# First pass of a two-hop graph layer: one 16-bit row of bucket numbers, 22 chunks a register load, both source one-hots made per chunk

## What was changed

Three rows in SBUF, the bucket number plus one as 16-bit words, the adjacency offset and the sum offset as 32-bit words, become one 16-bit row that holds the bucket number plus two. TensorE reads 22 words of it every 22 chunks instead of 8 words of each row every 8 chunks, and works out both offsets from the word by register arithmetic. With plus two, the two banks of sums change places, and the first clears are ordered anew. On VectorE `near` and `near_w` were made for two chunks at a time, the second as a product of the first with broadcast weights; now each chunk has three operations with per-partition operands, and no wait of VectorE for itself between them.

```diff
+TURNS = 22
...
-        chunk_sb = sb("chunk_sb", [65, NCH], I32)
-        chunk_turn, chunk_adj, chunk_sum = [chunk_sb[32 * k:32 * k + 1, :] for k in range(3)]
-        chunk_turn = chunk_turn.bitcast(U16)[:, 0:NCH]
+        chunk_turn = sb("chunk_turn", [1, NCH], U16)[:, :]
...
-        eoff = chunk_sb[0:1, 0:TT]
+        eoff = sb("eoff", [1, TT], I32)
...
-                nc.tensor.matmul(ps[0:65, 7, 0:NCH], ones[0:NK, 0:65], below_t, start=True, stop=True).then_inc(small_mm_out, 1)
+                nc.tensor.matmul(ps[0:1, 7, 0:NCH], ones[0:NK, 0:1], below_t, start=True, stop=True).then_inc(small_mm_out, 1)
...
                 for q in range(NCH):
-                    if q % 8 == 0:
-                        turn, adj_at, sum_at = [in_registers(ON_PE, row, q, 8, most, least) for row, most, least in
-                                                ((chunk_turn, NK, 1), (chunk_adj, SPLIT, 0), (chunk_sum, 512, 0))]
+                    if q % TURNS == 0:
+                        turns_of = in_registers(ON_PE, chunk_turn, q, TURNS, NK + 1, 2)
+                    turn = turns_of[q % TURNS]
+                    adj_at, sum_at = (turn & 1) * SPLIT, (turn & 2) * 256
                     g = q % NROW
                     pe.wait_ge(row_gathered[g], 16 * (q // NROW + 1))
                     pe.wait_ge(chunk_onehot, q + 1)
-                    pe.wait_ge(bucket_cleared, turn[q % 8])
-                    nc.tensor.matmul(flat[:, SUM_AT:][:, bass.ds(sum_at[q % 8], C)], near_w[:, q % NOH, :], rows[:, g, :],
+                    pe.wait_ge(bucket_cleared, turn)
+                    nc.tensor.matmul(flat[:, SUM_AT:][:, bass.ds(sum_at, C)], near_w[:, q % NOH, :], rows[:, g, :],
                                      start=False, stop=True, skip_group_check=True)
                     for at in range(0, SPLIT, 512):
-                        nc.tensor.matmul(flat[:, at:][:, bass.ds(adj_at[q % 8], 512)], near[:, q % NOH, :],
+                        nc.tensor.matmul(flat[:, at:][:, bass.ds(adj_at, 512)], near[:, q % NOH, :],
                                          far[:, q % NOC, at:at + 512], start=False, stop=True, skip_group_check=True)
-                    last = nc.tensor.matmul(flat[:, SUM_AT + C:][:, bass.ds(sum_at[q % 8], TAIL)], near[:, q % NOH, :],
+                    last = nc.tensor.matmul(flat[:, SUM_AT + C:][:, bass.ds(sum_at, TAIL)], near[:, q % NOH, :],
                                             far[:, q % NOC, SPLIT:WIDE], start=False, stop=True, skip_group_check=True)
...
                 act.wait_ge(sort_ready, 1)
                 for k in range(2):
-                    clear_bank_group(SUM_AT + 512 * k, C + TAIL)
+                    sums_clear = clear_bank_group(SUM_AT + 512 * k, C + TAIL)
+                sums_clear.then_inc(bucket_cleared, 1)
+                for k in range(2):
                     clear_bank_group(SPLIT * k, SPLIT).then_inc(bucket_cleared, 1)
...
-                        sum_at = SUM_AT + 512 * (s % 2)
+                        sum_at = SUM_AT + 512 * ((s + 1) % 2)
...
-                for k, row in enumerate((chunk_turn, chunk_adj, chunk_sum)):
-                    got = ps[32 * k:32 * k + 1, 7, 0:NCH]
-                    ch(V.tensor_scalar(row, got, float(NK - 1), 1.0 if k == 0 else 0.0, ALU.min, ALU.add), wait=(k == 2))
-                ch(V.tensor_scalar(chunk_adj, chunk_adj, 1, None, ALU.bitwise_and), wait=False)
-                ch(V.tensor_scalar(chunk_sum, chunk_sum, 2, 8, ALU.bitwise_and, ALU.logical_shift_left))
-                ch(V.tensor_scalar(chunk_adj, chunk_adj, float(SPLIT), None, ALU.mult))
+                ch(V.tensor_scalar(chunk_turn, ps[0:1, 7, 0:NCH], float(NK - 1), 2.0, ALU.min, ALU.add))
...
-            def pair(words, q):
-                return words[:, q:q + 2].rearrange("p (g a) -> p g a", a=1).to_broadcast([P, 2, P])
-
             for q in range(NCH):
                 if q >= NOC:
                     dve.wait_ge(chunk_mm, 1 + q - NOC + 1)
-                if q % 2 == 0:
-                    g = q % NOH
-                    ch(V.tensor_tensor(near[:, g:g + 2, :], iota_h[:, 0:P].rearrange("p (a n) -> p a n", a=1).to_broadcast([P, 2, P]),
-                                       pair(low_s, q), ALU.is_equal), wait=False)
-                    V.tensor_scalar(far[:, q % NOC, :], iota_h[:, :], rel_s[:, q:q + 1], None, ALU.is_equal)
-                    ch.sync()
-                    V.tensor_tensor(near_w[:, g:g + 2, :], near[:, g:g + 2, :], pair(wgt_s, q), ALU.mult).then_inc(chunk_onehot, 1)
-                else:
-                    V.tensor_scalar(far[:, q % NOC, :], iota_h[:, :], rel_s[:, q:q + 1], None, ALU.is_equal).then_inc(chunk_onehot, 1)
+                V.tensor_scalar(near_w[:, q % NOH, :], iota_f[:, :], low_s[:, q:q + 1], wgt_s[:, q:q + 1], ALU.is_equal, ALU.mult)
+                V.tensor_scalar(near[:, q % NOH, :], iota_h[:, 0:P], low_s[:, q:q + 1], None, ALU.is_equal)
+                V.tensor_scalar(far[:, q % NOC, :], iota_h[:, :], rel_s[:, q:q + 1], None, ALU.is_equal).then_inc(chunk_onehot, 1)
```

## The computation

```python
def gnn0(x, weight, edge_val, edge_row, edge_col):      # (weight, edge_weight, src, dst)
    support = x @ weight
    msgs = support[edge_col] * edge_val[:, None]
    out = segment_sum(msgs, edge_row, num_segments=3125)
    return relu(out)

def gnn1(x, edge_index, W, b):                          # two hops over edges and self-loops
    ...
    deg = segment_sum(ones_like(col), col)
    dinv = where(deg > 0, rsqrt(deg), 0)
    norm = dinv[row] * dinv[col]
    for _ in range(2):
        h = segment_sum(h[row] * norm[:, None], col)
    return log_softmax(h @ W.T + b, axis=1)

x = x + gnn0(layernorm(x), L0_gnn_weight, edge_weight, src, dst)
x = x + ffn0(layernorm(x))     # 8 experts, the top 2
x = x + gnn1(layernorm(x), stack([src, dst]), L1_gnn_W, L1_gnn_b)
x = x + ffn1(layernorm(x))     # 8 experts, the top 2
```

## The kernel as it stood

| | |
|---|---|
| time before, median of 3 runs (lowest to highest) | 2918.67 us (2917.39 to 2918.83) |
| profiled execution: its time, its span | 2919.98 us, 2918.2 us |
| busy in the whole span | PE 2291.6, DVE 1255.9, ACT 859.7, POOL 897.8 us |
| the stretch 481 to 1209 us, almost all of the first pass | 728.0 us |
| busy in that stretch | PE 609.7, DVE 403.9, ACT 163.8, POOL 462.0 us |
| share of TensorE's full clock granted in that stretch | 0.88 |

### Its profile

How to read it: one execution, slowest core, us unless ns; L and a number is a source line. 1 busy time by engine, 2 the same in 40 slices (tenths; PEclk the granted TensorE clock), 3 DMA queues, 4 the chain that set the end, 5 groups by cost and what they waited for, 6 DMA issues and landing times.

```text
span 2918.2 us, 39392 instructions
## 1 busy us (share of the span) xinstructions
PE 2291.6 (79%) x10668; PEld 1596.5 (55%) x10669; DVE 1255.9 (43%) x3231; ACT 859.7 (29%) x1842; POOL 897.8 (31%) x1015
## 2 busy tenths in 40 slices
PE   4749935888888888448999998089999999469970
PEld 3625512444444444246777775078888888446650
DVE  8999934555555555553233322410000003542223
ACT  2539931222222222012222222032222223324430
POOL 0037776666666666201111111600000000012226
PEclk9969977888888888759999999599999999579995
DMA  5500002334343334510011101421222114112224
GB/s 181 162 1 1 1 1 79 108 105 115 101 112 105 110 106 108 85 50 29 29 31 31 31 31 57 132 91 68 79 78 82 68 34 147 59 34 61 61 59 123
DMA packets 150239, 214.63 MB, mean 74 GB/s; under 512 B 33581, under 2 KB 121463, under 8 KB 146820
## 3 DMA queue, kind: packets, MB, share of 16 engines
q0 software_dynamic: 37408, 86.91, 11.6%
q1 hardware_dynamic: 99172, 109.73, 11.4%
q10 hardware_dynamic: 13568, 16.76, 1.8%
HBM read 163.79 MB, written 49.53 MB: 73 GB/s over the span
## 4 chain that ended last, share of the span: by engine, by line
PE 67%; DVE 13%; POOL 8%; issue 7%; DMA 3%; ACT 1%; POOLq 0%; DVEq 0%; SPq 0%; ACTq 0%
PE ps L739 19%; PE ps L722 11%; PE ps L719 9%; PE ps L769 9%; PE ps L790 9%; POOL sorted_t L544 5%; PE ps L774 4%; PE ps L760 2%; POOL A L581 2%; PE ps L615 2%; DVE X L1125 2%; DMA A<-y_t,istage 1%; DVE S L1071 1%; DVE X L1251 1%; PE ps L753 1%
## 5 line engine op out<-in xcount | busy, mean ns | idle before, releaser
L530 POOL DMA_INDIRECT X<-support_t,idx_s x440 | 477.1, 1084 | 266.8 <-PE ps L724 138.3
L719 PE MATMUL ps<-X,S 128*128 128x256 f32 x880 | 342.5, 475 | 193.7 <-DMA X<-support_t,idx_s 73.7
L722 PE MATMUL ps<-X 128*128 128x512 bf16 x1320 | 405.1, 421 | 0.0
L739 PE MATMUL ps<-A,W 128*128 128x256 f32 x1250 | 271.4, 380 | 87.4 <-DVE A L1088 87.4
L739 PEld LDWEIGHTS ps<-A,W 128*128 128x128 f32 x1250 | 238.5, 191 | 120.3 <-DVE A L1088 87.8
L719 PEld LDWEIGHTS ps<-X,S 128*128 128x128 f32 x880 | 151.3, 215 | 266.1 <-issue 228.2
L517 POOL COPY istage<-token_of 128x2 int32 (+1 forms) x56 | 10.5, 187 | 922.4 <-DVE token_of L1372 805.9
L790 PE MATMUL ps<-W,A 128*128 x1120 | 273.8, 387 | 1.9 <-ACT A L972 1.1
L739 PE MATMUL ps<-W 128*128 128x256 f32 x1250 | 270.1, 379 | 0.9 <-DVE W L1264 0.9
L769 PE MATMUL ps<-W,A 128*128 x896 | 267.8, 451 | 0.6 <-ACT A L965 0.6
L1048 ACT ACTIVATE W<-W 128x1280 f32<-128x1280 uint16 (+1 forms) x130 | 148.2, 1216 | 374.4 <-PE ps L739 374.4
(11 more groups left out here) (244 smaller groups left out, 2760.6 us busy)
## 6 DMA issues: line engine op xcount, KB each, us to landing
W<-adj_t SPq DMA_DIRECT2D x24, 1600.0 KB, 6.6
y_t<-A SPq DMA_DIRECT2D x112, 128.0 KB, 1.7
A<-in_L_ffn_w_dram ACTq DMA_DIRECT2D x16, 640.0 KB
adj_t<-S SPq DMA_DIRECT2D x25, 384.0 KB, 3.1
adj_t<-X SPq DMA_DIRECT2D x25, 384.0 KB, 2.9
W<-in_L_ffn_W_dram SPq DMA_DIRECT2D x16, 512.0 KB, 9.5
X<-support_t,idx_s POOLq DMA_INDIRECT x440, 3.0
xn_t<-A SPq DMA_DIRECT2D x26, 256.0 KB, 2.2
```

The lines of the kernel that those rows point to most:

```text
L530: pool.indirect_dma_start(rows[:, g, :], None, support_t, bass.IndirectOffsetOnAxis(ap=idx_s[:, q:q + 1], axis=0)).then_inc(row_gathered[g ...
L719: nc.tensor.matmul(flat[:, SUM_AT:][:, bass.ds(sum_at[q % 8], C)], near_w[:, q % NOH, :], rows[:, g, :], start=False, stop=True, skip_grou ...
L722: nc.tensor.matmul(flat[:, at:][:, bass.ds(adj_at[q % 8], 512)], near[:, q % NOH, :], far[:, q % NOC, at:at + 512], start=False, stop=True ...
L739: last = nc.tensor.matmul(ps[:, t % 4, 0:C], adj[k % 2][:, s, tt * P:(tt + 1) * P], u[:, s, :], start=(s == 0), stop=(s == NB - 1))
```

## Expected

The prediction took TensorE's queue to bound the first pass. It summed 23 us of idle time and 38 us of slower clock saved, less 5 us taken back, to -56 us: 2862 us, range 2825 to 2900.

## Measured

The kernel now needs 2.8% less time.

The changed kernel takes 2837.01 us (median of 4 runs, 2834.57 to 2840.68) against 2918.03 us before (2916.83 to 2918.83): 0.9724 of it, with a 95% interval of 0.9707 to 0.9741. That is 81 us less. The profiled execution has a span of 2833.8 us, 84.4 less than before, and nearly all of it lies in the first pass.

The account below looks back on a forecast made before the run.

Parts of the forecast that it names:

- What bounds the pass: First pass: TensorE's queue bounds it, 1.19 us a chunk plus stops filled by register loads, though the row names VectorE.
- The length of a long load: TensorE's new register load: twenty-two 16-bit words at about 0.265 us a word would take 5.8 us.
- The length of a stop: TensorE between batches: 5.8 us load, less 2 us overlapped, plus 0.4 us of restart, some 4.2 us.
- The sum of 84 us for the new stops: First pass: 20 stops of some 4.2 us each, 84 us in all against 107 before.
- the added register arithmetic hides behind matmuls: TensorE's queue: working out offsets in registers would be hidden behind matmuls; no separate cost given.
- The idle time saved: TensorE's stops in the first pass: 84 us against 107, so 23 us saved.
- The clock's share: Chunks at lower clock after TensorE's stops: cost 46 us against 84, so 38 us saved.
- The price of a longer stop: Slower clock after each longer TensorE stop: say 2.3 us, against about 1.5 us each before.
- The 5 us taken back: First pass: 5 us off the gain, as TensorE may catch up with gathers and bucket clears may show.
- The way to a slower end: 22-word load costs more than linearly or overlaps nothing: 20 stops of 7 us, about 2930 us; chance of slower 0.08.
- Why the words are slow: Register loads: the long load must be the 16-bit one, at about 0.265 us a word.

## Looking back

### Why the prediction was right, and where its sizes were off

The main cause of the 81 us is that TensorE spends less time waiting for words to come into its registers, and less at the lower clock behind those waits. Idle time at the head of a chunk fell from 120 to 88 us and the time lost to the lower clock from about 98 to 50 us, in a pass that went from 742 to 662 us; 4 us more came from an earlier start. The point forecast was 2862 us and the range 2825 to 2900, so the direction and the mechanism held and the gain was too small by 25 us. What made the waits shorter in sum is one row of words in place of three, and not the longer batch: with one row and still 8 words a load the kernel took 2772.5 us, 146 less than before, and 22 words a load gave 64 of them back.

- **What bounds the pass.** The prediction said TensorE's queue, at 1.19 us a chunk plus stops in which registers are loaded, although the profile names VectorE for most of the idle time. This holds. With the old paired one-hots put back into the changed kernel it took 2841.9 us against 2837.0, within the uncertainty. With only the new one-hots put into the kernel before it took 2937.2 us, 19 us more than the 2918.7 beside it, and VectorE's 64 us in the idle row shrank to 6 while the row's sum grew from 120 to 131. In the trace of the kernel before, the chunk behind each of the 54 stops starts 0.27 us after the end of a load.
- **The length of a long load.** The forecast was 5.8 us for 22 words of 16 bits, at 0.265 us a word. The median was 5.31 and the shortest 5.19; with 8 words instead of 22 in the changed kernel the shortest was 1.92, so a word costs (5.19 - 1.92) / 14 = 0.23 us. Close.
- **The length of a stop.** 5.8 less 2 us hidden plus 0.4 of restart was to be 4.2 us. Measured were 4.0 to 5.0 us, 85 us for the 19 stops in the pass. The load was shorter than thought, but only about 1.4 us of it were hidden, where the old loads hid 1.9. The sum of 84 us for the new stops came true by luck: the shorter load, the smaller hidden part and one stop fewer cancelled. That the added register arithmetic hides behind matmuls was wrong in part. With the paired one-hots in both kernels, TensorE's queue took 0.91 us instead of 0.70 from its last wait to the load, the hidden part fell from 1.94 to 1.51 us, and the next chunk started 0.37 us after the load instead of 0.27; the new one-hots took the last 0.1 us of the hidden part.
- **The idle time saved**, forecast as 23 us, was 32. The mis-sized side is the one before: 107 us is the idle row's 120 less the 13 it puts down to ScalarE, and those 13 were load stops too, five of 2.4 to 2.8 us, behind which the next chunk started 0.27 us after a load as behind the rest. Against that, 88 us of idle time were left and not 84. The typical old stop was not 1.9 us either: 22 of the 54 were 2.35 us or longer, because single loads among them were.
- **The clock's share**, forecast as 84 going to 46 us, went from about 98 to 50, so 48 saved and not 38. The 84 came from a stretch that lacks the first chunks: 432 of the 440 ran in it, so its excess was 94 us, and the whole pass has 98. The price of a longer stop, guessed at 2.3 us, is 50 / 19, about 2.6 us; but with fewer stops the whole was still smaller.
- **The 5 us taken back** for gathers and bucket clears were hardly spent: TensorE waited 2 to 3 us for gathers, and the 4.5 us named after bucket clears were a load stop. The earlier start of the pass, 4 us, was not in the sum. It belongs to the shorter table work, since the kernel with the change but the old one-hots starts the pass at 461.9 us, and the old tables with the new one-hots at 464.8.
- **The way to a slower end** was that 22 words cost more than in proportion, or hide nothing, for about 2930 us. Neither happened. Its own terms, 20 stops of 7 us against 107 us at an unchanged low clock, give 33 us more and so some 2952 us. Yet the thought had something in it. Long loads are dear: with 8 words instead of 22, and otherwise the changed kernel, the time was 2772.5 us, 64 us better. Going from 8 words to 22 gave part of the gain back, since the cost goes by the word and longer stops hide a smaller share and are followed by half clock. The 54 stops of 0.7 to 1.8 us with 8 words left the clock at 1.00 (490 to 1050 us).
- **Why the words are slow.** The prediction laid it to their 16 bits. With 32-bit words, 22 a load, half of the loads took 1.85 us or somewhat more and half still 5.2 or more, by where in the row they began; with 20 words, each load at a multiple of 80 bytes, all took about 1.36 us, and with 8, at multiples of 32 bytes, 0.59 us, where eight 16-bit words took 1.92. So width and start both count.

What stays open is how the gain divides between the dropped rows and the one-hots with 8 words a load, since one row with the old one-hots was not run at 8 words. Whether the 22 words would have paid with three rows wasn't tried either, nor the new order of the clears by itself; no stop in either trace ends with a clear.

### What to carry to other kernels

An idle time that ends, each time by the same short interval, behind a register load of the same engine (0.27 us here, at 54 stops of 54) belongs to the load, whatever engine the wait is put down to; look at the engine's queue, and put back one part alone before blaming another engine. Cut the words first: one row in place of three took 146 us off with batches of 8, and no longer batch paid here. Weigh a batch of loads by words times the price of a word, against what the queued work can hide, rather than by how many loads there are: short loads more often cost this kernel 59 us of idle time at full clock, long ones 88 us and half clock behind them. Once the loads are hidden, the next limit, here the gathers at about 1.31 us each (575 us for 440), takes over at once, and a better load is worth nothing more.

### What the runs showed of the hardware

A load of 16-bit words into TensorE's registers took 1.92 us for 8 words and 5.19 for 22, about 0.23 us a word. ScalarE's ten 16-bit words took 2.3 to 3.1 us, medians 2.7 to 2.8, a similar rate. 32-bit words from a start at a multiple of 32 or 80 bytes took 0.59 us for 8 and 1.36 for 20, 0.77 us for 12 words more; 22 of them took at least 1.85 us from an even multiple of 88 bytes and at least 5.2 us from an odd one. These fit a reading in groups of four, each as dear as a single slow word, with the two words left over of 22 read singly; this grouping is an inference from five numbers and not shown. It doesn't explain the kernel before, where the second row's eight 32-bit words took 0.59 us and the third row's, from the same offsets, 0.76.

The Trainium skill, "DMA: Bandwidth & Descriptors", section "Latency and other measured facts", gives about 600 ns as the floor of a `tensor_load`. Eight aligned 32-bit words come out at it here, 0.59 us, but a single word took 0.30 us in the later stages of this kernel, so the measurement is below that floor.

GpSimd's gathers were shorter beside the new one-hots. In the pass GpSimd was busy 449 us in the changed kernel and 512 us with the paired ones put back. TensorE waited 7 us for gathers then instead of 2 to 3, so little of it lies on its path while stops let the gathers catch up.

TensorE's granted clock stayed at its full level, 2.4 GHz, through 54 stops of 0.7 to 1.8 us (1.00 from 490 to 1050 us with 8 16-bit words a load), and stood at half of it, 1.2 GHz, for the chunks behind stops of 4 to 5 us (0.51 from 662.1 to 666.7 us in the changed kernel). Behind a 1.9 us stop of the kernel before, the first chunk still ran at full clock (1.00 from 711.5 to 712.7 us) and the second at half:

```profile
712.70:715.00 2.30, 2.30 (x7) 1.11 (x6) 0.71 (x1) 0.00 (x0) 1.69 (x3) 0.51 0.36 114
```
